# Group comparison, capacity code and start of the inversion in the routing of the 64-expert layers

## The edit

The group comparison is made with 15 smaller operations instead of four large ones. The selection is written in bf16 at once and read from there. The running count starts from expert number times 4096 instead of zero, and a constant row of column codes replaces the capacity compare, the offset and the minus one. The inversion's first eight tiles are placed within the shared expert's units 6 and 7, four in each, on ScalarE and TensorE.

```diff
@@ -344,7 +344,8 @@
...
-def shared_act(nc, act, R, n0, n1):
+def shared_act(nc, act, R, n0, n1, between=()):
+
     def copy_down(n, u, first):
@@ -356,6 +357,8 @@
...
         nc.scalar.copy(R["su"][:, u], R["psU"][:]).then_inc(R["s_uc"], 1)
+        if last is not None and last in between:
+            between[last]()
         if first != n0:
@@ -400,12 +403,15 @@
...
-def positions(nc, dve, c, counts, pos, psP, psC, s_pos, s_posread, E):
+def positions(nc, dve, c, counts, pos, psP, psC, s_pos, s_posread, E, origin=None):
...
     per = BLK // E
-    c.link(nc.vector.memset(counts(0), 0.0))
+    if origin is None:
+        c.link(nc.vector.memset(counts(0), 0.0))
+    else:
+        c.link(nc.vector.tensor_copy(counts(0), origin))
     for r in range(NT // per):
@@ -449,14 +455,14 @@
...
     over = lambda a, n: a.unsqueeze(2).broadcast_to((P, K, n))
-    columns_of = lambda n: R["iota"][:, 0:n].unsqueeze(1).broadcast_to((P, K, n))
+    each_of = lambda a: a.unsqueeze(1).broadcast_to(tuple([P, K, a.shape[1]]))
     def tile(t, tt, first):
...
         own, of_tile = slice(tt * K, (tt + 1) * K), ds(t * K, K)
-        nc.vector.tensor_tensor(R["ohr"][:, own, 0:NCOL], columns_of(NCOL), over(R["cf"][:, of_tile], NCOL),
+        nc.vector.tensor_tensor(R["ohr"][:, own, 0:NCOL], each_of(R["col_code"]), over(R["cf"][:, of_tile], NCOL),
                                 ALU.is_equal).then_inc(R["s_ohr"], 1)
-        nc.vector.tensor_tensor(R["ohp"][:, own, :], columns_of(P), over(R["pf"][:, of_tile], P),
+        nc.vector.tensor_tensor(R["ohp"][:, own, :], each_of(R["iota"]), over(R["pf"][:, of_tile], P),
                                 ALU.is_equal).then_inc(R["s_ohp"], 1)
@@ -466,14 +472,13 @@
...
-def invert_tiles_act(nc, act, R, K, NCOL):
-
-    with act.Fori(0, NT // TU) as i:
-        for tt in range(TU):
-            own, t = slice(tt * K, (tt + 1) * K), i * TU + tt
-            act.wait_ge(R["s_ohr"], t + 1)
-            nc.scalar.activation(R["ohc"][:, own, 0:NCOL], R["ohr"][:, own, 0:NCOL], ACT.Copy,
-                                 scale=R["code"][:, ds(t, 1)]).then_inc(R["s_oh"], 1)
+def invert_tiles_act(nc, act, R, K, NCOL, i):
+
+    for tt in range(TU):
+        own, t = slice(tt * K, (tt + 1) * K), i * TU + tt
+        act.wait_ge(R["s_ohr"], t + 1)
+        nc.scalar.activation(R["ohc"][:, own, 0:NCOL], R["ohr"][:, own, 0:NCOL], ACT.Copy,
+                             scale=R["code"][:, ds(t, 1)]).then_inc(R["s_oh"], 1)
@@ -515,7 +520,7 @@
...
         R = shared_res(sc, 1, x, xnT, wg, wu, wd)
-        scv, sfc, w1, w2, sel, wn, pos = (sc.sb(n, [P, N]) for n in ("scv", "sfc", "w1", "w2", "sel", "wn", "pos"))
+        scv, sfc, w1, w2, wn, pos = (sc.sb(n, [P, N]) for n in ("scv", "sfc", "w1", "w2", "wn", "pos"))
         selh = sc.sb("selh", [P, N], BF16)
@@ -527,7 +532,7 @@
...
         R.update(psI=psP, ohp=sc.sb("ohp", [P, TU * K0, P], F16), ohc=sc.sb("ohc", [P, TU * K0, P], F16),
-                 iota=C["iota_h"], code=C["code"], dummy=C["dummy"], pf=sc.sb("pf", [P, NT * K0], F16),
+                 iota=C["iota_h"], col_code=C["slot_column"], code=C["code"], dummy=C["dummy"], pf=sc.sb("pf", [P, NT * K0], F16),
                  cf=sc.sb("cf", [P, NT * K0], F16), ohr=sfc[:].bitcast(F16).rearrange("p (k n) -> p k n", n=P), s_oh=sc.sem("oh"),
@@ -561,8 +566,10 @@
...
                 nc.scalar.activation(scv[:], logits[:], ACT.Sigmoid).then_inc(s_sc, 1)
-                shared_act(nc, act, R, 0, NB)
-                invert_tiles_act(nc, act, R, K0, P)
+                shared_act(nc, act, R, 0, NB, {2: lambda: invert_tiles_act(nc, act, R, K0, P, 0),
+                                               1: lambda: invert_tiles_act(nc, act, R, K0, P, 1)})
+                with act.Fori(2, NT // TU) as i:
+                    invert_tiles_act(nc, act, R, K0, P, i)
@@ -570,8 +577,9 @@
...
                 invert = lambda a, b: invert_pe(nc, pe, R, K0, P, range(a, b))
-                shared_pe(nc, pe, R, NB, {4: lambda: place(0, 1, 2, 3)})
-                invert(0, NT)
+                shared_pe(nc, pe, R, NB, {4: lambda: place(0, 1, 2, 3), NB - 2: lambda: invert(0, TU),
+                                          NB - 1: lambda: invert(TU, 2 * TU)})
+                invert(2 * TU, NT)
@@ -603,12 +611,12 @@
...
                 g3 = te(gs[:], NG0)
-                other, own = g3.unsqueeze(2).broadcast_to((P, NT, NG0, NG0)), g3.unsqueeze(3).broadcast_to((P, NT, NG0, NG0))
-                c.step(v.tensor_tensor(pair(w1), other, own, ALU.is_gt))
-                c.link(v.tensor_tensor(pair(w2), other, own, ALU.is_equal))
-                low = C["lower"][:].rearrange("p (g h) -> p g h", h=NG0).unsqueeze(1).broadcast_to((P, NT, NG0, NG0))
-                c.link(v.tensor_tensor(pair(w2), pair(w2), low, ALU.mult))
-                c.link(v.tensor_tensor(w1[:], w1[:], w2[:], ALU.add))
+                for g in range(NG0):
+                    own = lambda n: g3[:, :, g:g + 1].broadcast_to((P, NT, n))
+                    last = v.tensor_tensor(pair(w1)[:, :, g, g:NG0], g3[:, :, g:NG0], own(NG0 - g), ALU.is_gt)
+                    if g:
+                        last = v.tensor_tensor(pair(w1)[:, :, g, 0:g], g3[:, :, 0:g], own(g), ALU.is_ge)
+                c.link(last)
                 c.link(v.tensor_reduce(te(gm[:], NG0), pair(w1), AX.X, ALU.add))
@@ -622,10 +630,9 @@
...
                 c.link(last)
-                c.link(v.tensor_scalar(sel[:], w2[:], NEG_BIG, None, ALU.is_le))
-                v.tensor_copy(selh[:], sel[:]).then_inc(s_sel, 1)
-
-                c.link(v.tensor_tensor(w1[:], scv[:], sel[:], ALU.mult))
+                v.tensor_scalar(selh[:], w2[:], NEG_BIG, None, ALU.is_le).then_inc(s_sel, 1)
+                dve.wait_ge(s_sel, 1)
+                c.link(v.tensor_tensor(w1[:], scv[:], selh[:], ALU.mult))
                 c.link(v.tensor_reduce(rs[:], te(w1[:]), AX.X, ALU.add))
@@ -635,15 +642,12 @@
...
                 counts = lambda t, n=1: scv[:, t * E0:(t + n) * E0] if t < NT else w2[:, 0:E0]
-                positions(nc, dve, c, counts, pos, psP, psC, s_pos, s_pr, E0)
-
-                c.step(v.scalar_tensor_tensor(w1[:], pos[:], float(CAP), sel[:], ALU.is_lt, ALU.mult))
-                c.link(v.tensor_tensor(te(pos[:]), te(pos[:]), C["ecol1"][:].unsqueeze(1).broadcast_to((P, NT, E0)), ALU.add))
-                c.link(v.tensor_tensor(pos[:], pos[:], w1[:], ALU.mult))
+                positions(nc, dve, c, counts, pos, psP, psC, s_pos, s_pr, E0, C["origin"])
+
+                c.link(v.tensor_tensor(pos[:], pos[:], selh[:], ALU.mult))
                 for t in range(NT):
...
                 c.link(last)
-                c.link(v.tensor_scalar(m8[:], m8[:], -1.0, None, ALU.add))
                 split_slots(nc, c, m8[:], si[:], (sa[:], sb_[:]), R["pf"][:], R["cf"][:])
@@ -1972,7 +1976,7 @@
...
-F32_CONSTS = (("ident", P), ("code", NT), ("dummy", 1), ("ecol1", E0), ("lower", NG0 * NG0), ("rev1", E1),
+F32_CONSTS = (("ident", P), ("code", NT), ("dummy", 1), ("origin", E0), ("rev1", E1),
               ("iota", P), ("hmean", NHEAD * VW // P * NHEAD), ("hspread", NHEAD * VW), ("merge", P // 2), ("lam_mul", 1),
@@ -1993,8 +1997,7 @@
...
         ident=np.eye(P), code=np.where(t < T // 2, t - T // 2, t - T // 2 + 1).reshape(NT, P).T,
-        dummy=(DUMMY + p)[:, None], ecol1=row(np.arange(E0) * CAP + 1),
-        lower=row((np.arange(NG0)[None, :] < np.arange(NG0)[:, None]).reshape(-1)),
+        dummy=(DUMMY + p)[:, None], origin=row(np.arange(E0) * T),
         rev1=row(E1 - np.arange(E1)), iota=row(p), 
@@ -2017,7 +2020,7 @@
...
         "c_f32": np.concatenate([f[n] for n, _ in F32_CONSTS], 1).astype(np.float32),
-        "c_f16": row(p).astype(np.float16), "c_bf16": bf16(np.concatenate([h[n] for n, _ in BF16_CONSTS], 1)),
+        "c_f16": np.concatenate([row(p), row(p // S0 * (T // P) + p % S0)], 1).astype(np.float16), "c_bf16": bf16(np.concatenate([h[n] for n, _ in BF16_CONSTS], 1)),
         "c_q": bf16(q.reshape(-1, S)), "c_k": bf16(k.reshape(-1, S)),
@@ -2025,7 +2028,7 @@
...
-    f, h, b = sc.sb("cf", list(D["c_f32"].shape)), sc.sb("ch", [P, P], F16), sc.sb("cb", list(D["c_bf16"].shape), BF16)
+    f, h, b = sc.sb("cf", list(D["c_f32"].shape)), sc.sb("ch", [P, 2 * P], F16), sc.sb("cb", list(D["c_bf16"].shape), BF16)
     s_in = si.sem("inputs")
@@ -2044,7 +2047,7 @@
...
                 row_stats(nc, x, stats, range(q * NT // 4, (q + 1) * NT // 4))
-    C = {"iota_h": h[:]}
+    C = {"iota_h": h[:, 0:P], "slot_column": h[:, P:2 * P]}
     for buf, names in ((f, F32_CONSTS), (b, BF16_CONSTS)):
```

## What the kernel has to compute

```python
# T = 4096 tokens, H = 256, E, K, NG, TG, CAP = 64, 8, 8, 4, 256
scores = sigmoid(x @ gate_weight.T)
sfc = scores + e_bias
group_scores = top_k(sfc.reshape(T, NG, E // NG), 2)[0].sum(-1)
_, gidx = top_k(group_scores, TG)                     # 4 of 8 groups
tmp = where(expert's group is in gidx, sfc, 0.0)
_, topk_idx = top_k(tmp, K)                           # 8 of 64 experts
topk_w = 2.5 * take(scores, topk_idx) / sum
# position of a token in an expert's list = how many earlier tokens chose it;
# positions of CAP and more are dropped; xe[expert, pos] = token
out = sum over the token's experts of weight * expert(xe) + shared_expert(x)
```

## Where the time went without the edit

| what | value |
|---|---|
| time, median of 3 (lowest to highest) | 6039.06 us (6032.36 to 6046.11) |
| the profiled execution: its time, its span | 6041.49 us, 6039.6 us |
| busy PE / DVE / ACT / POOL, whole span | 85% / 56% / 43% / 28% |
| first routing: four group comparison operations, L607, L608, L610, L611 | 2.3 + 4.4 + 4.3 + 4.3 us |
| selection and its bf16 copy, L625, L626 | 1.2 + 3.2 us |
| capacity compare, expert offset, minus one, L640, L641, L646 | 2.3 + 2.3 + 0.3 us |
| an addition of two 128x512 blocks on VectorE (L414, reads PSUM) | 0.69 us |
| TensorE busy from 100 to 120 us (granted clock 0.53), and from 180 to 200 us (0.50) | 2.70 us, 8.97 us |
| GpSimd additions and multiplications 128x1024 from 60 to 100 us | 2.4 to 4.4 us each |
| second routing: first and last start of L457 | 1979.1 and 2064.4 us |

### Its profile

The page is one execution under the profiler, slowest core; times in us unless marked ns, Lnnn a source line. Parts: engine busy times, 40 slices in busy tenths (PEclk is TensorE's granted clock), DMA queues, the critical chain, the costliest instruction groups (busy, mean ns, idle before and its releaser), DMA issues. The chain is left out here.

```text
span 6039.6 us, 97003 instructions
## 1 busy us (share of the span) xinstructions
PE 5137.7 (85%) x30108; PEld 2783.8 (46%) x30112; DVE 3404.9 (56%) x6345; ACT 2581.3 (43%) x5102; POOL 1664.5 (28%) x1544
## 2 busy tenths in 40 slices
PE   7566489999977666499969999999999999799997
PEld 3455233333335455358953333333333333255796
DVE  7511568887836611331138788777778777444111
ACT  2311226666652311122224366666666666613221
POOL 2488311111101388443321011111111111003332
PEclk9778789999988787799989899999999999989998
DMA  3467552222222376608967212212211221110797
GB/s 105 121 147 150 146 143 47 47 66 74 47 70 91 95 150 148 148 1 281 333 208 222 51 43 60 47 40 51 58 41 39 61 48 42 43 66 14 246 323 266
DMA packets 503652, 660.71 MB, mean 109 GB/s; under 512 B 147310, under 2 KB 358318, under 8 KB 497998
## 3 DMA queue, kind: packets, MB, share of 16 engines
q1 hardware_dynamic: 370158, 500.99, 26.3%
q0 software_dynamic: 133056, 154.15, 13.0%
HBM read 489.33 MB, written 164.20 MB: 108 GB/s over the span
## 5 line engine op out<-in xcount | busy, mean ns | idle before, releaser
L1700 DVE TENSOR_REDUCE ea_mx<-ea_psA 128x1 f32<-128x512 f32 (+3 forms) x2304 | 1377.3, 653 | 320.3 <-PE ea_psA L1564 230.1
L1682 ACT ACTIVATE ea_pr<-ea_psB 128x512 f32<-128x512 f32 (+3 forms) x2560 | 1212.7, 536 | 664.3 <-PE ea_psB L1587 339.3
L1564 PE MATMUL ea_psA<-ex_kx,ex_qx 99*128 99x512 bf16 (+3 forms) x2560 | 883.7, 361 | 30.1 <-DVE ea_mx L1700 24.5
L1587 PE MATMUL ea_psB<-ex_qx,ex_kx 99*128 99x512 bf16 (+3 forms) x2560 | 867.5, 353 | 39.1 <-issue 22.6
L1700 DVE TENSOR_REDUCE ba_mx<-ba_psA 128x1 f32<-128x512 f32 (+3 forms) x1152 | 685.3, 653 | 140.7 <-PE ba_psA L1564 97.6
L1682 ACT ACTIVATE ba_pr<-ba_psB 128x512 f32<-128x512 f32 (+3 forms) x1280 | 603.1, 536 | 310.4 <-PE ba_psB L1590 159.7
L1602 PE MATMUL ea_psO<-ea_pr,ea_vx 128*32 128x512 f32 (+3 forms) x5120 | 607.9, 547 | 2.6 <-ACT ea_pr L1682 0.4
L1564 PEld LDWEIGHTS ea_psA<-ex_kx,ex_qx 99*128 99x128 bf16 x2560 | 252.3, 99 | 594.2 <-DVE ea_mx L1700 447.1
L1564 PE MATMUL ba_psA<-bx_kx,bx_qx 108*128 108x512 bf16 (+3 forms) x1280 | 446.3, 365 | 24.6 <-DVE ba_mx L1700 19.0
L1587 PE MATMUL ba_psB<-bx_qx,bx_kx 108*128 108x512 bf16 (+3 forms) x1280 | 428.4, 353 | 8.9 <-issue 7.3
L1587 PEld LDWEIGHTS ea_psB<-ex_qx,ex_kx 99*128 99x128 bf16 x2560 | 250.2, 99 | 300.4 <-ACT ea_pr L1682 136.6
(11 more groups left out here) (529 smaller groups left out, 8324.2 us busy)
## 6 DMA issues: line engine op xcount, KB each, us to landing
de_wg<-in_L_rg SPq DMA_DIRECT2D x64, 512.0 KB, 4.8
de_wu<-in_L_ru SPq DMA_DIRECT2D x64, 512.0 KB, 5.8
de_wd<-in_L_rd SPq DMA_DIRECT2D x64, 512.0 KB, 7.1
fe_wg<-in_L_rg SPq DMA_DIRECT2D x64, 512.0 KB, 4.8
fe_wu<-in_L_ru SPq DMA_DIRECT2D x64, 512.0 KB, 5.9
fe_wd<-in_L_rd SPq DMA_DIRECT2D x64, 512.0 KB, 7.0
ae_w<-in_L_w SPq DMA_DIRECT2D x64, 384.0 KB, 3.7
ce_w<-in_L_w SPq DMA_DIRECT2D x64, 384.0 KB, 3.8
```

The lines of the kernel that those rows point to most:

```text
L1564: last = nc.tensor.matmul(psA[:, slot, at:at + n], qx[0:KB, s, hh, t * P:(t + 1) * P], kx[0:KB, s, hh, k:k + n], start=True, stop=not diag)
L1587: last = nc.tensor.matmul(psB[:, slot, off:BLK], kx[0:KB, s, hh, kt * P:(kt + 1) * P], qx[0:KB, s, hh, Q * BLK + off:(Q + 1) * BLK], start ...
L1682: nc.scalar.activation(pr[:, j % 2, hh, off:BLK], psB[:, exp_slot(n), off:BLK], ACT.Exp).then_inc(s_exp, 1)
L1700: v.tensor_reduce(out, src, AX.X, ALU.max).then_inc(s_ar, 1)
```

## A guess before measuring

VectorE was taken to set the pace in two routings, through the chain to the positions, then the inversion. Net per routing 10 - 13 + 18 = 15 us, two routings 31 us, giving 6008 us, range 5994 to 6021.

## Measured

About level: a run takes 0.43% less time than it did.

The changed kernel takes 6006.24 us (median of 6 runs, 6000.67 to 6018.86), the kernel before in the same sessions 6040.1 us (6 runs, 6030.71 to 6050.69). The two medians lie 33.9 us apart. The ratio estimated from these runs is 0.9957 with a 95% interval of 0.9938 to 0.9976, so 26 us faster, between 14 and 37; the 33.9 us lie inside that. The profiled execution of the changed kernel took 6018.86 us, with a span of 6017.0 us against 6039.6 before.

What follows compares the result with a forecast made beforehand.

Steps and rivals of the forecast that it cites:

- 10 us from earlier positions: VectorE's chain ahead of unit 4's down product: cheaper group comparison and one-pass selection bring positions 8 to 12 us earlier.
- 13 us because eight early tiles hold the shared expert back: Shared expert's units 6 and 7: ScalarE's copy and scalings and TensorE's last tile delay it 13 us for both sets.
- 18 us that these tiles save: Inversion behind the shared expert: VectorE restarts at tile 12 instead of tile 4, 8 x 2.27 = 18 us less.
- the 2.1 us that some large operations carry: VectorE's group operations: the 2.1 us separating L608 from L607 was read as GpSimd running beside it.
- 6.4 us of delay for each set of four early tiles: Units 6 and 7: one ScalarE copy, four scalings and TensorE's last tile hold the shared expert back about 6.4 us.
- The step that missed: Capacity operations on VectorE, 4.9 us: they lie where it later idled 10.95 us, so give nothing by themselves.
- 10 - 13 + 18: Net gain per routing: earlier positions, less the shared expert's delay, plus the early tiles' saving; 15 us.
- The way to the other side: Small strided operations each pay 2.1 us, 32 us instead of 4; each routing loses 10 us, 6059 us; slower had chance 0.02.

## Looking back

### Why the prediction was right, and what it missed

Main cause of the outcome: in each of two routings VectorE's chain up to the positions became 8.7 us shorter, and TensorE, which waits for them in the middle of the shared expert, went on that much earlier. That came from comparing the groups with fifteen small operations (7.7 us with their disturbances in the first routing, instead of 15.4) and from a selection of one pass instead of two. With these VectorE changes and the inversion left behind the shared expert the routing took 167.6 us against 177.0 before; with the inversion begun in the shared expert's last two units as well it took 162.2 us. Over both routings that is 28.6 us by the traces; the times put the whole kernel at 26 us faster, between 14 and 37.

- The prediction said 15 us per routing and 6008 us: 10 us from earlier positions, less 13 us because eight early tiles hold the shared expert back, plus 18 us that these tiles save. Measured are 14.8 and 13.8 us and 6006.24 us. By the time at which VectorE takes the inversion up again behind the shared expert, the terms are 9.4 - 12.7 + 18.2 = 14.9. That the forecast lies within 2 us of the median is in part luck: the traces give 28.6 us for both routings where it had 31, and the six times of the changed kernel spread over 18 us.
- It had the positions 8 to 12 us earlier and used 10. By the traces, from the bias addition to the first count, it is 54.75 us before (109.65 - 54.90) and 46.06 us after (102.26 - 56.20): 8.7 us. (The 9.4 us above hold 0.7 us more, as TensorE's unit 4 down product took 4.86 us and not 5.58 in the kernel with the late inversion.) In the first routing the fifteen small comparisons took 7.7 us, two disturbances included, where the four large ones took 15.4, and the selection 1.2 us instead of 4.5; in the second they took 5.5 us and 3.4 us. What the prediction left out is the operation that the column code adds to this chain: the copy of the origin took 2.33 us where the memset took 0.11, since it met a GpSimd operation. That is why 11 us became 8.7: with only the comparison and the selection changed, and so with the memset, it was 43.9 us, 10.9 us less than before. With comparison and selection put back as before and all else as in the changed kernel, the first count came 54.8 us after the bias addition again (109.75 - 54.95), and the routings took 171.1 and 171.9 us.
- It read the 2.1 us that some large operations carry as GpSimd running beside them. With GpSimd's work cut to 8 columns the same four operations took 9.2 us instead of 15.4 and the routing 165.4 us instead of 177.0. The reading holds, and it prices the cause: without most of GpSimd's work the routing of before is 11.6 us shorter, and 10.4 us of that are there by the first count.
- It had 6.4 us of delay for each set of four early tiles, 13 us in all. The restart came 12.7 us later than with the inversion behind the shared expert, of which 0.6 us (unit 4's down product, 5.45 against 4.86 us) lies ahead of the tiles.
- The step that missed: it said of the capacity operations, 4.9 us, that they give nothing by themselves, since VectorE idles there later. That holds while the inversion is late (165.2 to 166.7 us without the column code, 167.6 us with it), but in the changed kernel they carry 4.4 us: with them put back the routing took 166.6 us, although its positions came 2.2 us earlier. The early inversion took the slack away that hid them: ScalarE now waited for VectorE's tiles 2 and 3, and the down products of units 6 and 7 took 2.5 us more. And it is the condition of the term above: the early inversion alone, on the kernel before, gained nothing (177.1 and 176.9 us, ratio 1.0 with 0.9983 to 1.0017), as VectorE's tile 3 then came too late for unit 6, and the shared expert was held back by 18.2 us and not by 12 to 13. So 10 - 13 + 18 was the right sum for the whole change, and would have been wrong for its parts. The prediction used the earlier tile 3 for its 6.4 us without saying so.
- The way to the other side that it named, each of the fifteen small operations disturbed, didn't come: two were in the first routing and one in the second. Its sum for that case is also some 2 us low, as fifteen times 0.3 and 2.1 us are 36 us and not 32.

Left open: what makes the untouched stages of profiled runs differ by 6 to 12 us either way. It was not tried.

**The clock.** The prediction left TensorE's clock out. It matters in the parts. With the capacity operations put back, TensorE stood 1.94 and 1.26 us before the matmuls of tiles 2 and 3 in unit 6; its granted clock was 0.50 from 136 to 142 us, that is 1.2 GHz and not 2.4, and 0.70 from 142 to 148 us, and the product that began at 142.49 us took 5.19 us instead of 3.67. In the changed kernel the clock was 1.00 from 136 to 152 us. The down product of unit 4, behind the wait for the positions, took 5.58 us in the first routing of the kernel before and 4.64 us in the second, as much as these two routings differ by (177.0 and 176.1 us).

### What to carry to other kernels

Slack that hides an operation belongs to the schedule, not to the operation: when one part of a change starts a consumer earlier, price the other parts again, since what was hidden may now be what the consumer waits for. A step that is moved into a busy stage both saves its time at the end and holds that stage back; here 18.2 us saved cost 12 to 13 us with its input ready, and 18.2 us with its input late. Where an effect is as large as the spread of single times, compare the stage in the traces: the two routings of one run agreed within 1.5 us here, while single times of one kernel spread over 18 to 42 us.

### What the runs showed of the hardware

A VectorE operation and a GpSimd operation can block each other for most of an operation, and in these rows the one that began later paid. In the changed kernel VectorE's copy at 99.90 us met a GpSimd product begun at 99.12 us and took 2.33 us. With the group comparison and selection put back, the same copy began at 109.52 us, clear of GpSimd, and took 0.19 us. Elsewhere GpSimd paid: its two operations of 2.35 us took 4.11 and 4.45 us where VectorE's multiplications of 2.29 us had begun just ahead of them, at 78.11 and 92.22 us. These rows are GpSimd's in the changed kernel:

```profile
71.49 2.35 POOL L375 TENSOR_TENSOR all_x<-all_x,ar_sd 128x1024 f32<-128x1024 f32 x1 [1.04 <-ACT ar_sd L352]
78.50 4.11 POOL L382 TENSOR_TENSOR ar_h<-ar_sg,ar_su 128x1024 f32<-128x1024 f32 x1 [4.66 <-ACT ar_su L359]
...
92.29 4.45 POOL L375 TENSOR_TENSOR all_x<-all_x,ar_sd 128x1024 f32 x1 [1.20 <-ACT ar_sd L352]
99.12 3.05 POOL L382 TENSOR_TENSOR ar_h<-ar_sg,ar_su 128x1024 f32<-128x1024 f32 x1 [2.38 <-ACT ar_su L359]
```

Not every VectorE operation pays. With the capacity compare put back, a memset and eight counts that read PSUM ran at full speed within a GpSimd operation from 97.84 to 100.87 us:

```profile
98.63 0.11 DVE L412 MEMSET ar_scv<- 128x64 f32 x1
98.78 2.00 DVE L419 TENSOR_TENSOR ar_scv<-ar_scv,ar_psC 128x64 f32<-128x64 f32 x8
```

The Trainium skill, page "SBUF — State Buffer", section "Who interferes with whom", says that a VectorE instruction with two SBUF inputs contends with a GpSimd instruction that reads SBUF, that copies, casts and tensor_scalar can contend too when they run in a 2-port performance mode, and that a VectorE instruction with at most one SBUF input, outside those modes, does not contend. The traces agree: two-input operations (4.3 to 4.4 us against 2.3), the cast of the kernel before (3.24 us against 1.23 us) and the changed kernel's copy (2.33 us against 0.19) are lengthened, the memset and the counts with a PSUM input are not.

Fifteen short operations were not lengthened more often than four long ones: two of them in the first routing and one in the second, against three of the four. Each GpSimd operation that lengthened any lengthened one, the one that it met. In the second routing a GpSimd addition began at 1900.79 us among the short comparisons, lengthened none of them and took 3.99 us itself: 2.35 us before its end is 1902.43 us, and the last comparison ended at 1902.55 us. So the row of short operations held it up as one long one would.

```profile
1900.79 3.99 POOL L375 TENSOR_TENSOR all_x<-all_x,cr_sd 128x1024 f32<-128x1024 f32 x1 [1.05 <-ACT cr_sd L352]
```
